# A fused linear-attention and feed-forward kernel on one core: the reciprocals of the denominators go through DRAM instead of TensorE, and the order of the two gatings is swapped

## The chip, the cores and the metric

The kernel runs on one core of a Trainium2 chip. The metric is the device time of one execution in microseconds (us). The page and the rows below come from one profiled execution of the same kernel. PE is TensorE's matrix unit, PEld its weight loads, DVE is VectorE, ACT ScalarE, POOL GpSimd, and SP the engine that only issues transfers here.

## The reference

```python
x = L0_attn_x                                    # 8 x 512 x 128, float32
x = x + layernorm(attn(layernorm(x)))            # 16 heads of 64
x = x + layernorm(ffn(layernorm(x)))

def attn(x):
    q, k = elu(x @ Wq) + 1, elu(x @ Wk) + 1      # per head
    v, g = x @ Wv, sigmoid(x @ Wg + bg)
    kv, k_sum = k.T @ v, k.sum(tokens)           # per head
    z = 1 / clip(q @ k_sum, 1e-6)                # one number per head and token
    out = (q * SCALE) @ kv * z * g
    return out @ Wo

def ffn(x):                                      # per batch of 512 tokens
    xr, xk = mu * x + (1 - mu) * x_shifted_by_one_token
    return sigmoid(xr @ W_r.T) * (relu(xk @ W_k.T) ** 2 @ W_v.T)
```

## The kernel before

All data of one batch element (512 tokens, 128 channels) fits on the chip, and the eight batch elements go through a software pipeline. Every engine has its order written out by hand: `first()` for batch 0, `body(b, par, two)` for batches 1 to 6 (a loop over pairs in the middle), and `final()` for batch 7 and the drain. Engines meet only at counting semaphores, through `need(engine, semaphore, batch, per batch, n)`.

In `body(b)` TensorE works on three batches at once. For batch b it makes the key products (`project_k`, eight of 128 tokens by 512 columns), the key-by-input sums (`add_ktx`), the query products (`project_q`), the first gate products (`project_g`), the small products `ktv` and the `denominators`. For batch b-1 it makes the rest of the gate products, the `numerators` (q times kv) and the output products (`project_out`). For batch b-2 it makes the feed-forward part (`tail_x2`, `tail_k`, `tail_r`, `tail_v`, `tail_mix`). Every large product is three matmuls (`split_matmul`, lines 266 to 268), because each float32 operand is split into a rounded part and a rest: ACT rounds (`k_hi` line 838, `o_hi` line 876), POOL makes the rests (`k_lo` line 1694, `o_lo` line 1700). For a key or query product ACT makes an exponential (`e`) and DVE combines it with the PSUM bank (`elu_k`, `elu_q`); two banks of `ybank` alternate, so the next product but one waits for that.

How the reciprocals reach the data: `denominators` (line 411) puts the 16 heads on four groups of 32 rows, 512 tokens long. DVE clips them (`den`). TensorE transposes `den` so that tokens lie on rows (`transpose_den`), DVE takes the reciprocals there and splits them in two parts (`zt`), TensorE transposes them back (`transpose_z`), ACT copies them (`take_z`), and eight products with a 0/1 matrix (`broadcast_z`, line 433) set each head's row on the 64 rows of its channels, in two banks that alternate. DVE multiplies each into the gate:

```python
def gate_z(b, c, banks):           # th = (1 + tanh) * z          line 1307
def gate_numerator(b, c, banks):   # o  = th * numerators         line 1313
```

In `body` the eight `gate_z` stand between the `elu_k`, and the eight `gate_numerator` between the `elu_q`. `tail_mix` transposes the feed-forward result `mix_t` back before its layernorm; `tail_r` and `tail_v` are one float32 matmul of 512 columns each.

## Time and profile before

| what | value |
|---|---|
| median of 3 runs | 385.91 us (385.75 to 386.58) |
| the profiled execution | 385.74 us, of which the span of instructions is 383.9 us |
| granted TensorE clock, mean | 0.993 |
| busy: PE, DVE, ACT, POOL | 95%, 73%, 71%, 60% of the span |
| denominators of batch 0, of batch 7 | start at 33.96 us, at 337.91 us |

The table is read so: the profiled execution is the one that the rows describe, its own time is 1.84 us above its span, and it lies 0.17 us below the median. The stretch from one batch's denominators to the next's is called an interval below. There are seven, and they hold 303.95 us.

### The profile page before, as it was taken

The numbers are of one execution on the slowest core, as the hardware profiler recorded it, in microseconds if no ns is written. First come the engines' busy times: TensorE is split into PE (matmuls) and PEld (weight loads), VectorE is DVE, ScalarE is ACT, GpSimd is POOL, SyncE is SP. The second block draws the span as 40 slices with busy tenths as digits, with TensorE's granted clock in tenths as the row PEclk, the third lists the DMA queues.
The fourth block names the chain that finished last, engine by engine and source line by source line (L and its number), as shares of the span: only waits on it lengthen the run. The fifth ranks groups of instructions, "written<-read, shape, count | busy, mean of one in ns | idle before, by whom it ended". The sixth has DMA issues, their size and how long they took to land.

```text
span 383.9 us, 6945 instructions
## 1 busy us (share of the span) xinstructions
PE 365.3 (95%) x1955; PEld 245.3 (64%) x1955; DVE 280.8 (73%) x708; ACT 271.8 (71%) x484; POOL 230.6 (60%) x252
## 2 busy tenths in 40 slices
PE   6999999999999999999999999999999999999963
PEld 4776766676566666676656776667656776674541
DVE  5786687389865888569865898658875886578665
ACT  6977975579576994588765995589756995649422
POOL 2563477545955667645865657656765676626843
PEclk9999999999999999999999999999999999999988
DMA  7600101000001100020000200020000100002001
GB/s 258 173 1 3 56 0 46 11 1 3 0 1 33 53 0 1 2 83 0 0 0 0 82 0 0 0 82 3 1 2 0 55 3 1 2 0 56 1 1 55
DMA packets 16509, 10.23 MB, mean 27 GB/s; under 512 B 2017, under 2 KB 15841, under 8 KB 16482
## 3 DMA queue, kind: packets, MB, share of 16 engines
q1 hardware_dynamic: 15808, 9.51, 8.4%
q10 hardware_dynamic: 674, 0.40, 0.3%
q8 instruction: 12, 0.20, 0.2%
q14 instruction: 15, 0.12, 0.1%
HBM read 7.81 MB, written 2.10 MB: 26 GB/s over the span
## 4 chain that ended last, share of the span: by engine, by line
PE 91%; DVE 5%; ACT 2%; issue 1%; POOL 1%; DVEq 0%; ACTq 0%; POOLq 0%
PE bank L266 21%; PE bank L268 19%; PE bank L267 19%; PE bank L451 8%; PE bank L272 5%; PE bank L411 4%; PE bank L433 4%; PE bank L374 2%; PE bank L482 2%; PE bank L491 2%; PE bank L486 2%; PE bank L290 1%; ACT e L832 1%; DVE k L1258 1%; PE bank L503 1%
## 5 line engine op out<-in xcount | busy, mean ns | idle before, releaser
L1694 POOL TENSOR_TENSOR k_lo<-k,k_hi 128x512 fp32r<-128x512 f32 x64 | 81.7, 1299 | 40.2 <-ACT k_hi L838 40.0
L1700 POOL TENSOR_TENSOR o_lo<-gate_out,o_hi 128x512 fp32r<-128x512 f32 x64 | 81.4, 1285 | 37.3 <-ACT o_hi L876 37.1
L846 ACT ACTIVATE e<-bank,minus 128x512 f32<-128x512 f32 x64 | 43.0, 682 | 36.0 <-PE bank L268 35.7
L266 PE MATMUL bank<-xt_hi,whi 128*128 128x512 f32 x128 | 57.5, 449 | 0.1
L1264 DVE SCALAR_TENSOR_TENSOR q<-e,bank 128x512 f32<-128x512 f32 x64 | 42.6, 682 | 19.7 <-ACT e L846 18.0
L857 ACT ACTIVATE gate_out<-bank,bias 128x512 f32<-128x512 f32 x64 | 43.8, 688 | 11.2 <-PE bank L268 10.9
L1258 DVE SCALAR_TENSOR_TENSOR k<-e,bank 128x512 f32<-128x512 f32 x64 | 42.4, 685 | 11.3 <-ACT e L832 8.8
L268 PE MATMUL bank<-xt_hi,wlo 128*128 128x512 f32 x128 | 50.6, 396 | 0.0
L267 PE MATMUL bank<-xt_lo,whi 128*128 128x512 f32 x128 | 50.5, 395 | 0.0
L1313 DVE TENSOR_TENSOR gate_out<-gate_out,bank 128x512 f32<-128x512 f32 x64 | 41.5, 679 | 10.5 <-PE bank L451 10.4
L876 ACT ACTIVATE o_hi<-gate_out 128x512 fp32r<-128x512 f32 x64 | 39.1, 627 | 9.2 <-DVE gate_out L1313 7.7
L1307 DVE SCALAR_TENSOR_TENSOR gate_out<-gate_out,bank 128x512 f32<-128x512 f32 x64 | 41.7, 681 | 5.0 <-PE bank L433 5.0
L832 ACT ACTIVATE e<-bank,minus 128x512 f32<-128x512 f32 x64 | 42.0, 683 | 3.3 <-PE bank L268 2.9
L838 ACT ACTIVATE k_hi<-k 128x512 fp32r<-128x512 f32 x64 | 38.3, 628 | 3.9 <-DVE k L1258 2.5
L266 PEld LDWEIGHTS bank<-xt_hi,whi 128*128 128x128 f32 x128 | 24.1, 188 | 18.9 <-issue 6.4
L451 PE MATMUL bank<-q,kv 64*64 64x512 f32 x256 | 34.6, 614 | 0.2 <-DVE gate_out L1307 0.2
L266 PE MATMUL bank<-whi,xt_hi 128*128 128x512 f32 x64 | 26.7, 417 | 3.1 <-DVE k L1258 3.1
L1656 POOL TENSOR_TENSOR rstd<-var_eps,power 128x4 f32<-128x4 f32 x28 | 28.3, 1010 | 2.2
L266 PE MATMUL bank<-o_hi,whi_o 128*128 128x512 f32 x64 | 29.5, 460 | 0.0
L268 PEld LDWEIGHTS bank<-xt_hi,wlo 128*128 128x128 f32 x128 | 24.0, 188 | 5.7
L267 PEld LDWEIGHTS bank<-xt_lo,whi 128*128 128x128 f32 x128 | 24.3, 190 | 5.2 <-issue 1.9
L266 PE MATMUL bank<-k_hi,xn_hi 128*128 128x512 f32 x64 | 26.6, 415 | 0.0
(139 smaller groups left out, 708.7 us busy)
## 6 DMA issues: line engine op xcount, KB each, us to landing
x_res<-in_L_attn_x_dram SPq DMA_DIRECT2D x8, 256.0 KB, 3.2
x_in<-in_L_attn_x_dram SPq DMA_DIRECT2D x7, 256.0 KB, 2.9
out_dram<-y_out SPq DMA_DIRECT2D x6, 256.0 KB, 2.4
cst<-in_consts_dram SPq DMA_DIRECT2D x1, 640.0 KB, 5.4
tail<-in_L_attn_Wk_dram SPq DMA_DIRECT2D x1, 512.0 KB, 5.1
tail<-in_L_attn_Wq_dram SPq DMA_DIRECT2D x1, 512.0 KB, 5.8
tail<-in_L_attn_Wg_dram SPq DMA_DIRECT2D x1, 512.0 KB, 6.9
tail<-in_L_attn_Wv_dram SPq DMA_DIRECT2D x1, 512.0 KB, 7.7
```

What stands on the lines that cost most here:

```text
L266: pe.matmul(dst, s_hi, m_hi, start=start, stop=False)
L267: pe.matmul(dst, s_hi, m_lo, start=False, stop=False)
L268: return pe.matmul(dst, s_lo, m_hi, start=False, stop=stop)
L451: mm = pe.matmul(banks[row][D * col:D * col + D, :], kv[rows, j, :], q[rows, j, :], start=True, stop=True, tile_position=(D * row, D * col ...
L832: act.activation(e[:, i % RING, :], kbank(b, i)[:, :], ACT.Exp, bias=minus1[:, 0:1]).then_inc(ek_ready, 1)
L846: act.activation(e[:, c % RING, :], ybank[c % 2][:, :], ACT.Exp, bias=minus1[:, 0:1]).then_inc(eq_ready, 1)
L857: act.activation(th[:, c, :], gbank[c][:, :], ACT.Tanh, bias=bias[:, c:c + 1], scale=0.5).then_inc(th_ready, 1)
L1258: dve.scalar_tensor_tensor(k[:, i % RING, :], e[:, i % RING, :], 1.0, kbank(b, i)[:, :], ALU.min, ALU.max).then_inc(k_ready, 1)
L1264: dve.scalar_tensor_tensor(q[:, c, :], e[:, c % RING, :], 1.0, ybank[c % 2][:, :], ALU.min, ALU.max).then_inc(q_ready, 1)
L1307: dve.scalar_tensor_tensor(th[:, c, :], th[:, c, :], 1.0, banks[c % 2][:, :], ALU.add, ALU.mult).then_inc(gz_ready, 1)
L1694: pool.tensor_tensor(k_lo[:, i % RING, :], k[:, i % RING, :], k_hi[:, i % RING, :].bitcast(F32), ALU.subtract).then_inc(klo_ready, 1)
L1700: pool.tensor_tensor(o_lo[:, c % RING, :], o[:, c, :], o_hi[:, c % RING, :].bitcast(F32), ALU.subtract).then_inc(olo_ready, 1)
```

## The change

The reciprocals leave TensorE. `denominators` now writes all 16 heads on 16 rows, once for each quarter of the tokens (four column groups of 32, 128 tokens each), as 32 small matmuls where there were eight. DVE clips and inverts a 128 by 128 tile (`recip`). SP (`spread_z`) stores it with four transfers to a DRAM tensor `z_all`, waits until they have landed, and reads it back with eight transfers of 256 KB that set each head's row on 64 partitions of a tile `z`. `transpose_den`, `transpose_z`, `broadcast_z` and `take_z` go.

The gates are applied in the other order: `gate_numerator` first (gate times numerators, from PSUM), then `gate_z` (times `z`, both operands in SBUF). The numerators of batch b-1 all stand in the key stretch of `body(b)`, in `ybank[2:4]` and in the banks of the output and the feed-forward products (`dbank`, `sbank`), alternately. The gate products use three banks, and three of them, instead of two, stand ahead of the denominators. `tail_r` and `tail_v` swap stationary and moving operand (`token_product`, four matmuls of 128 columns), so their result lies with tokens on rows, and `tail_mix` goes; its layernorm reads `mix_t` in SBUF. The orders of all engines are written anew.

```diff
-        gbank = [ybank[n] for n in (0, 1, 3, 0, 1, 3, 1, 3)]
+        gbank = [(ybank[0], ybank[1], abank[1])[c % 3] for c in range(NC)]
...
+        den, recip = sb("den", [P, P]), sb("recip", [P, P])
+        z = sb("z", [P, NC, T])
+        z_all = nc.dram_tensor("z_all", (H, T), F32).ap()
...
+            def spread_z(b):
+                need(sp, recip_ready, b, 1, 1)
+                for t in range(NT):
+                    sp.dma_start(z_all[:, P * t:P * t + P], recip[DW * t:DW * t + H, :]).then_inc(z_out, 16)
+                need(sp, z_out, b, 16 * NT, 16 * NT)
+                for i in range(QUADS):
+                    for s in range(2):
+                        sp.dma_start(z[D * s:D * s + D, 2 * i:2 * i + 2, :],
+                                     z_all.rearrange("(c s) n -> s c n", s=2)[s:s + 1, 2 * i:2 * i + 2, :]
+                                     .to_broadcast([D, 2, T])).then_inc(z_in[i], 16)
...
                 load_residual(b - 1, 1 - par)
+                spread_z(b)
                 if two:
                     store(b - 2)
...
                 elif i < 2:
-                    need(pe, th_ready, b, NC, (4, 7)[i] - NC)
+                    need(pe, th_ready, b, NC, (7, 8)[i] - NC)
...
-                need(pe, o_ready, b, NC, -1)
-                for half in range(2):
-                    for j in range(4):
-                        c = 4 * half + j
-                        mm = pe.matmul(ybank[2][DW * j:DW * j + DW, :], ksum_w[:, c, :], q[:, c, :],
-                                       start=half == 0, stop=half == 1, tile_position=(0, DW * j),
+                need(pe, gn_ready, b, NC, -1)
+                for c in range(NC):
+                    for t in range(NT):
+                        mm = pe.matmul(ybank[2][DW * t:DW * t + DW, 0:P], ksum_w[:, c, :], q[:, c, P * t:P * t + P],
+                                       start=c == 0, stop=c == NC - 1, tile_position=(0, DW * t),
                                        skip_group_check=True)
                 mm.then_inc(den_ready, 1)
-            def transpose_den(b):
-                need(pe, den_out, b, 1, 1)
-                transposes(ybank[2], lambda t: den[:, P * t:P * t + P]).then_inc(den_tr, 1)
-            def transpose_z(b):
-                need(pe, zt_ready, b, 1, 1)
-                transposes(ybank[2], lambda t: zt[:, t, :, :].bitcast(F32)).then_inc(z_tr, 1)
-            def broadcast_z(b, c, banks):
-                if isinstance(b, int) and b == 0 and c == 0:
-                    pe.wait_ge(sel_ready, 1)
-                if c == 0:
-                    need(pe, z_ready, b, 1, 1)
-                elif c == 1:
-                    need(pe, th_ready, b, NC, NC)
-                else:
-                    need(pe, gz_ready, b, NC, c - 1)
-                pe.matmul(banks[c % 2][:, :], sel[:, c, :], z[:, :], start=True, stop=True).then_inc(zb_ready, 1)
-            def numerators(b, p, banks, spare=0):
+            def numerators(b, p, banks, other=False):
                 if p == 0:
                     need(pe, kv_ready, b, 2, 2)
-                    if spare == 0:
-                        need(pe, gz_ready, b, NC, NC)
-                    else:
-                        need(pe, th_ready, b, NC, NC)
-                        need(pe, z_ready, b, 1, 1)
+                    need(pe, q_ready, b, NC, NC)
+                    need(pe, den_out, b, 1, 1)
+                elif other:
+                    need(pe, x1_ready, b, NT, 0)
+                    need(pe, mix_ready, b, 1, -1)
+                    if isinstance(b, int) and b == 0:
+                        pe.wait_ge(wm_ready, 2)
+                    if p == 3:
+                        need(pe, gn_ready, b, NC, 4)
+                elif isinstance(b, int) and b == B - 1:
+                    need(pe, th_ready, b, NC, 6)
+                    need(pe, gn_ready, b, NC, 2 * p - 2)
...
+            def token_product(dst, n, src, tiles_of):
+                for t in tiles_of:
+                    mm = pe.matmul(dst[:, P * t:P * t + P], src[:, P * t:P * t + P], wm_t[:, n, :], start=True, stop=True)
+                return mm
             def tail_r(b):
                 need(pe, relu_ready, b, 1, 1)
-                pe.matmul(sbank[:, :], wm_t[:, 0, :], xr, start=True, stop=True).then_inc(mr_ready, 1)
+                token_product(sbank, 0, xr, range(NT)).then_inc(mr_ready, 1)
             def tail_v(b):
                 need(pe, kact_ready, b, 1, 1)
                 need(pe, rt_ready, b, 1, 1)
-                pe.matmul(sbank[:, :], wm_t[:, 2, :], k_act[:, :], start=True, stop=True).then_inc(mv_ready, 1)
-            def tail_mix(b):
-                need(pe, mix_ready, b, 1, 1)
-                transposes(sbank, lambda t: mix_t[:, P * t:P * t + P]).then_inc(mix_tr, 1)
...
-            def take_z(b):
-                need(act, z_tr, b, 1, 1)
-                need(act, zb_ready, b, NC, 0)
-                act.activation(z[:, :], ybank[2][:, :], ACT.Copy).then_inc(z_ready, 1)
...
             def take_den(b):
                 need(dve, den_ready, b, 1, 1)
-                need(dve, den_tr, b, 1, 0)
-                dve.tensor_scalar(den[:, :], ybank[2][:, :], 1e-6, None, ALU.max).then_inc(den_out, 1)
+                dve.tensor_scalar(den[:, :], ybank[2][:, 0:P], 1e-6, None, ALU.max).then_inc(den_out, 1)
             def reciprocals(b):
-                if isinstance(b, int) and b == 0:
-                    dve.wait_ge(zt_zero, 1)
-                need(dve, den_tr, b, 1, 1)
-                cols = ybank[2][:, :].rearrange("p (t g w) -> p t g w", t=NT, w=DW)
-                recip = cols[:, :, :, 8:12]
-                dve.reciprocal(recip, cols[:, :, :, 0:4]).then_inc(zt_step, 1)
-                need(dve, zt_step, b, 2, 1)
-                need(dve, z_tr, b, 1, 0)
-                dve.tensor_copy(zt[:, :, :, 0:4], recip).then_inc(zt_step, 1)
-                need(dve, zt_step, b, 2, 2)
-                dve.tensor_tensor(zt[:, :, :, 4:8], recip, zt[:, :, :, 0:4].bitcast(F32),
-                                  ALU.subtract).then_inc(zt_ready, 1)
-            def gate_z(b, c, banks):
-                need(dve, zb_ready, b, NC, c + 1)
+                need(dve, den_out, b, 1, 1)
+                need(dve, z_out, b, 16 * NT, 0)
+                dve.reciprocal(recip[:, :], den[:, :]).then_inc(recip_ready, 1)
+            def gate_numerator(b, c, banks):
                 need(dve, th_ready, b, NC, c + 1)
+                need(dve, num_ready, b, QUADS, c // 2 + 1)
                 dve.scalar_tensor_tensor(th[:, c, :], th[:, c, :], 1.0, banks[c % 2][:, :],
-                                         ALU.add, ALU.mult).then_inc(gz_ready, 1)
-            def gate_numerator(b, c, banks):
-                need(dve, gz_ready, b, NC, c + 1)
-                need(dve, num_ready, b, QUADS, c // 2 + 1)
-                dve.tensor_tensor(o[:, c, :], th[:, c, :], banks[c % 2][:, :], ALU.mult).then_inc(o_ready, 1)
+                                         ALU.add, ALU.mult).then_inc(gn_ready, 1)
+            def gate_z(b, c):
+                need(dve, gn_ready, b, NC, c + 1)
+                need(dve, z_in[c // 2], b, 32, 32)
+                dve.tensor_tensor(o[:, c, :], th[:, c, :], z[:, c, :], ALU.mult).then_inc(o_ready, 1)
...
             def moments_mix(b):
-                need(dve, mix_tr, b, 1, 1)
+                need(dve, mix_ready, b, 1, 1)
                 need(dve, n3_ready, b, NT, 0)
-                moments(lambda t: sbank[:, P * t:P * t + P], stats3, mv3, st3, var3, b)
+                moments(lambda t: mix_t[:, P * t:P * t + P], stats3, mv3, st3, var3, b)
```

The orders at three places. On PE, in `body(1)` before, where batch 1's key products (`whi,xt_hi` and its rests) begin and `z,sel` is `broadcast_z`:

```order
L433 MATMUL bank<-z,sel 128x512
L266 MATMUL bank<-whi,xt_hi 128x512
L267 MATMUL bank<-wlo,xt_hi 128x512
L268 MATMUL bank<-whi,xt_lo 128x512
L266 MATMUL bank<-whi,xt_hi 128x512
L267 MATMUL bank<-wlo,xt_hi 128x512
L268 MATMUL bank<-whi,xt_lo 128x512
L433 MATMUL bank<-z,sel 128x512 x2
L266 MATMUL bank<-whi,xt_hi 128x512
L267 MATMUL bank<-wlo,xt_hi 128x512
L268 MATMUL bank<-whi,xt_lo 128x512
```

The same place in the changed kernel, where `q,kv` are the numerators:

```order
L451 MATMUL bank<-q,kv 64x512 x4
L278 MATMUL bank<-whi,xt_hi 128x512
L279 MATMUL bank<-wlo,xt_hi 128x512
L280 MATMUL bank<-whi,xt_lo 128x512
L278 MATMUL bank<-whi,xt_hi 128x512
L279 MATMUL bank<-wlo,xt_hi 128x512
L280 MATMUL bank<-whi,xt_lo 128x512
L451 MATMUL bank<-q,kv 64x512 x4
L278 MATMUL bank<-whi,xt_hi 128x512
L279 MATMUL bank<-wlo,xt_hi 128x512
L280 MATMUL bank<-whi,xt_lo 128x512
```

The matmuls that spread the reciprocals are gone between the key products, and numerators stand there, which came behind all key products before.

On DVE, the key stretch of `body(6)` before, from the first gate to the last `elu_k` (`k<-e,bank`); `gate_out<-gate_out,bank` is `gate_z`:

```order
L1307 SCALAR_TENSOR_TENSOR gate_out<-gate_out,bank 128x512
L1258 SCALAR_TENSOR_TENSOR k<-e,bank 128x512 x2
L1307 SCALAR_TENSOR_TENSOR gate_out<-gate_out,bank 128x512 x2
L1258 SCALAR_TENSOR_TENSOR k<-e,bank 128x512 x2
L1307 SCALAR_TENSOR_TENSOR gate_out<-gate_out,bank 128x512 x2
L1258 SCALAR_TENSOR_TENSOR k<-e,bank 128x512 x2
L1307 SCALAR_TENSOR_TENSOR gate_out<-gate_out,bank 128x512 x3
L1258 SCALAR_TENSOR_TENSOR k<-e,bank 128x512 x2
```

In the changed kernel the same stretch, to the gate behind the first `elu_q`; `gate_out<-gate_out,bank` is now `gate_numerator`, and `gate_out<-gate_out,z` is `gate_z`:

```order
L1247 SCALAR_TENSOR_TENSOR gate_out<-gate_out,bank 128x512 x2
L1209 SCALAR_TENSOR_TENSOR k<-e,bank 128x512 x2
L1247 SCALAR_TENSOR_TENSOR gate_out<-gate_out,bank 128x512 x2
L1209 SCALAR_TENSOR_TENSOR k<-e,bank 128x512 x2
L1253 TENSOR_TENSOR gate_out<-gate_out,z 128x512 x4
L1209 SCALAR_TENSOR_TENSOR k<-e,bank 128x512 x2
L1247 SCALAR_TENSOR_TENSOR gate_out<-gate_out,bank 128x512 x2
L1209 SCALAR_TENSOR_TENSOR k<-e,bank 128x512 x2
L1247 SCALAR_TENSOR_TENSOR gate_out<-gate_out,bank 128x512 x2
L1215 SCALAR_TENSOR_TENSOR q<-e,bank 128x512
L1253 TENSOR_TENSOR gate_out<-gate_out,z 128x512
```

Eight gates and eight `elu_k` have become twelve gates and eight `elu_k`, and a `gate_z` reads two SBUF tiles.

On SP, the transfers of `body(6)` and the following ones before:

```order
L230 DMA x_in<-in_L_attn_x_dram 128x4x128
L235 DMA x_res<-in_L_attn_x_dram 128x4x128
L239 DMA out_dram<-y_out 128x4x128
L235 DMA x_res<-in_L_attn_x_dram 128x4x128
L239 DMA out_dram<-y_out 128x4x128
L235 DMA x_res<-in_L_attn_x_dram 128x4x128
```

And in the changed kernel, where `z_all<-recip` and `z<-z_all` are `spread_z`:

```order
L226 DMA x_in<-in_L_attn_x_dram 128x4x128
L231 DMA x_res<-in_L_attn_x_dram 128x4x128
L242 DMA z_all<-recip 16x128 x4
L246 DMA z<-z_all 64x2x512 x8
L235 DMA out_dram<-y_out 128x4x128
L231 DMA x_res<-in_L_attn_x_dram 128x4x128
L235 DMA out_dram<-y_out 128x4x128
L231 DMA x_res<-in_L_attn_x_dram 128x4x128
```

Twelve transfers for each batch now stand between the loads of the inputs and the store of an earlier batch's result.

## Rows read from the trace of the kernel before

**Rows 1.** The page, parts 1 and 4: busy time; the chain that ended last.

```profile
PE 365.3 (95%) x1955; PEld 245.3 (64%) x1955; DVE 280.8 (73%) x708; ACT 271.8 (71%) x484; POOL 230.6 (60%) x252
...
PE 91%; DVE 5%; ACT 2%; issue 1%; POOL 1%; DVEq 0%; ACTq 0%; POOLq 0%
```

**Rows 2.** Windows: length; busy (count) of PE, PEld, DVE, ACT, POOL; clock; DMA share; GB/s.

```profile
207.10:251.16 44.06, 43.54 (x240) 29.32 (x239) 33.14 (x84) 32.79 (x59) 28.34 (x31) 1.00 0.06 18
...
294.96:337.91 42.95, 42.28 (x234) 28.12 (x233) 29.63 (x64) 32.02 (x57) 25.75 (x25) 1.00 0.05 13
337.91:363.30 25.39, 24.77 (x131) 14.64 (x130) 19.57 (x57) 17.10 (x33) 15.71 (x19) 1.00 0.08 22
363.30:383.90 20.60, 10.15 (x39) 6.89 (x38) 12.44 (x52) 5.51 (x14) 8.16 (x17) 0.88 0.09 26
```

**Rows 3.** Timeline of PE from 210 to 220 us: start, length, line, operation, count.

```profile
210.85 0.60 PE L272 MATMUL bank<-cst,den 128*128 128x128 f32 x4
211.28 0.60 PE L272 MATMUL bank<-cst,xn 128*128 128x128 f32 x4
...
214.95 0.39 PE L433 MATMUL bank<-z,sel 128*128 128x512 f32 x1
215.18 0.39 PE L266 MATMUL bank<-whi,xt_hi 128*128 128x512 f32 x1
...
216.57 0.62 PE L433 MATMUL bank<-z,sel 128*128 128x512 f32 x2
217.72 0.50 PE L266 MATMUL bank<-whi,xt_hi 128*128 128x512 f32 x1 [0.52 <-DVE k L1258]
...
219.22 0.88 PE L433 MATMUL bank<-z,sel 128*128 128x512 f32 x2
219.93 0.46 PE L266 MATMUL bank<-k_hi,xn_hi 128*128 128x512 f32 x1
```

**Rows 4.** Timeline of PE from 196 to 199 us.

```profile
196.25 1.02 PE L486 MATMUL bank<-tail,wm_t 128*128 128x512 f32 x2
197.20 1.16 PE L374 MATMUL bank<-wv_aug,ktx 128*64 128x66 f32 x32
198.28 1.09 PE L451 MATMUL bank<-q,kv 64*64 64x512 f32 x8
```

**Rows 5.** Groups by line and form: DVE, then PE.

```profile
L1313 DVE TENSOR_TENSOR gate_out<-gate_out,bank 128x512 f32<-128x512 f32 x64 | 41.5, 679 | 10.5 <-PE bank L451 10.4
L1286 DVE TENSOR_SCALAR den<-bank 128x512 f32<-128x512 f32 x8 | 5.5, 691 | 25.9 <-PE bank L411 25.9
...
L1295 DVE RECIPROCAL bank<-bank 128x64 f32<-128x64 f32 x8 | 4.5, 567 | 3.1 <-PE bank L272 3.1
...
L411 PE MATMUL bank<-q,ksum_w 128*32 128x512 f32 x128 | 15.4, 598 | 0.0
```

**Rows 6.** DMA issues with microseconds to landing; and one issue on SP.

```profile
x_in<-in_L_attn_x_dram SPq DMA_DIRECT2D x7, 256.0 KB, 2.9
out_dram<-y_out SPq DMA_DIRECT2D x6, 256.0 KB, 2.4
...
167.56 0.37 SPq L230 DMA_DIRECT2D x_in<-in_L_attn_x_dram  x1
```

**Rows 7.** The page, part 2: GB/s of the DMA engines in 40 slices.

```profile
GB/s 258 173 1 3 56 0 46 11 1 3 0 1 33 53 0 1 2 83 0 0 0 0 82 0 0 0 82 3 1 2 0 55 3 1 2 0 56 1 1 55
```

**Rows 8.** DVE and POOL around 25 us; then line 1694 over the whole trace.

```profile
24.57 1.22 DVE L1210 SCALAR_TENSOR_TENSOR gate_out<-wo_mean,gate_out 128x1024 f32<-128x1024 f32 x1
25.37 1.57 POOL L1694 TENSOR_TENSOR k_lo<-k,k_hi 128x512 fp32r<-128x512 f32 x1 [0.78 <-ACT k_hi L838]
...
L1694 POOL TENSOR_TENSOR k_lo<-k,k_hi x64: 1269/1297/1571, 14.6 to 318.7; 128x512 fp32r<-128x512 f32 x64
```

**Rows 9.** The chain that ended last, from 376 us on.

```profile
376.33 0.43 DVE mix_t L1420
376.81 0.45 PE bank L499 x2
```

539 lines of the change are left out of this document (246 added, 293 removed).

## The prediction

> **What bounds the kernel now.** I read the busy shares and the chain first. PE is busy for 95% of the span, and the chain that ended last runs over PE for 91% of it [rows 1]. The next busiest engine, DVE, stands at 73%. So a microsecond taken off PE's queue is a microsecond of the kernel, as long as no other engine steps in. The windows then tell where. Each interval (one denominators to the next) is 44.06 us with 43.54 us of PE busy, and next to it 33.14 us of DVE, 32.79 of ACT and 28.34 of POOL [rows 2]. PE is the limit in every interval, at the full clock. It is so no longer in the last 20.60 us, where PE is busy for half the time.
>
> Last I read PE's timeline inside an interval for what the change takes out, by starts and not by the lengths shown, since matmuls overlap. Four transposes take 0.43 us (210.85 to 211.28). A `broadcast_z` takes 0.23 us (214.95 to 215.18). Two key products take 1.39 us (215.18 to 216.57), so one large product is 0.70 us. And the broadcasts wait: the pair at 216.57 lets PE go on at 217.72, 1.15 us later where 0.46 would do, and the pair at 219.22 holds it for 0.71 us. That is 0.69 + 0.25 = 0.94 us of waiting for DVE in an interval [rows 3].
>
> **What PE loses and gains.** Removed in an interval: the transposes of `den`, of `zt` and of `mix_t` (three groups of one form, 3 x 0.43 = 1.29 us) and eight broadcasts (8 x 0.23 = 1.84 us), 3.13 us together. The first interval has no feed-forward part and so no `mix_t`: seven intervals give 7 x 3.13 - 0.43 = 21.5 us. The waits at the broadcasts go with them, 7 x 0.94 = 6.6 us.
>
> The denominators become 64 recorded matmuls of 128 columns where there were 16 of 512. The columns and the four concurrent groups stay, so the lower bound is today's 15.4 / 8 = 1.92 us [rows 5]. The upper bound is a price per matmul: 32 small ones of 66 columns take 1.08 us (197.20 to 198.28), 0.034 us each, so 64 take 2.2 us [rows 4]. I take 2.0, nearer the lower end, since 66 columns two groups wide already cost what their columns cost. That is +0.1 us, 7 x 0.1 = 0.7 us. `tail_r` and `tail_v` take 0.95 us each now (196.25 to 197.20) [rows 4]. As eight records of 128 columns they take at least 8 x 0.43 / 4 = 0.86 us by the transposes, which also load weights for every 128 columns [rows 3], and twice that if no load were hidden. I take no difference, as the nearer row says. The numerators only move.
>
> **What the other engines get.** DVE: the clip shrinks from 0.69 us to about a quarter, the reciprocals double from 64 to 128 columns (2 x 0.57 = 1.13 us) [rows 5], the two small splits go. The gates stay sixteen instructions of about 0.68 us. So DVE keeps about 33 us in an interval, and ACT loses `take_z`, a copy of one bank. If an interval shrinks to 40.5 us, DVE is busy for 81% of it and ACT for 80%. That is not yet a bound, but the margin is thinner than it was, and in one place it is gone: from the first key product to the first query product DVE now has 20 instructions (13.6 us at 0.68), while PE has eight key products, three numerators and four `add_ktx` there: 12 x 0.70 + 3 x 1.09 = 11.7 us [rows 3 to 5]. DVE's run shorter back to back, so the gap is between 0 and 1.9 us, and PE pays part of it as a wait for a bank. I take new waits of 0.6 us per interval, 4.2 us in all: nearer nothing than the upper end, since DVE can start on gates 0 and 1 before the first `elu_k` and PE has `add_ktx` to do meanwhile. The bounds are 0 and 2.4 us (the gap, and half a microsecond of a collision described below).
>
> **The way through DRAM.** It is hidden only if `z` is there in time. From the end of the denominators: clip and reciprocals 0.2 + 1.1 us, four stores issued at 0.37 us each, the last landing about 2.4 us after its issue as the result store does, so 5.3 us. Then eight reads at 0.37 us. The first pair should land about 2.9 us after its second issue, at 9.0 us [rows 6]. After that 512 KB per pair at 258 GB/s, the rate of the first slice of the kernel [rows 7], is 2.0 us each: 11.0, 13.0 and 15.0 us. The first use: ahead of it PE has five gate products, a transpose group, two numerators and four key products, 9 x 0.70 + 0.43 + 2 x 1.09 = 8.9 us, and the last key product then passes ACT and DVE (two instructions the size of a gate, 1.4 us): `gate_z` 0 at about 10.5 us, number 2 at 12. So the first pair is 1.5 us early and the second 1 us; the others are used 19 us in or later. I price it at nothing. SP stands at these waits until about 9 us; behind it queue the store of batch b-2 and the loads of x, which nobody needs for another ten microseconds or more (`moments_x` comes behind gate 4, the next `y_out` an interval later). A `gate_z` that waits for `z` would hold `elu_k` 4 and 5 on DVE, and through them key products 6 and 7.
>
> **The ends.** From the last denominators to the end of the last output product it is 25.39 us [rows 2]. PE loses 8 x 0.23 + 3 x 0.43 = 3.1 us there, but its last products wait for rounding (ACT) and rests (POOL) of one gate after another, and the four last gates now stand beside POOL's work. I take +0.6 us, between -2 and +2. In the very end the second transpose of `mix_t` (0.45 us and its wait) leaves a chain that goes DVE, PE, DVE [rows 9]: -0.7 us. The reordered start I take as nothing, within 0.5 us.
>
> **The sum:** 21.5 + 6.6 - 0.7 - 4.2 - 0.6 + 0.7 = 23.3 us. The profiled execution took 385.74 us (0.17 below the median): 385.74 - 23.3 = 362.4 us.
>
> **A collision that speaks against it.** Today every gate reads one operand from PSUM. The new `gate_z` reads two from SBUF. The trace has one long DVE instruction of that kind, line 1210 (24.57 to 25.79 us), and the POOL instruction that started during it took 1.57 us; the 64 of its line have a median of 1.297 us and a minimum of 1.269, and this one is the maximum [rows 8]. One event of +0.27 us, and POOL is the one that paid. The Trainium skill has a rule for this: "SBUF — State Buffer", section "Who interferes with whom", says that a VectorE instruction with two SBUF inputs contends with a GpSimd instruction that reads SBUF, and that the second to issue is blocked until the first is done. The row agrees in kind. By the row a gate costs POOL 0.27 us, 2.2 us in an interval, which POOL's slack of 12 us takes. By the rule a gate could also wait for a whole POOL instruction, 1.3 us.
>
> **Rivals.** (A) *The gates wait for POOL, and DVE becomes the bound.* POOL would be busy 28.3 of 40.5 us, 70%; a gate that finds it busy waits half an instruction, 0.65 us: 8 x 0.7 x 0.65 = 3.6 us, and DVE comes to 36.6 of 40.5 us. If two thirds reach PE it is 2.4 us in place of my 0.6: +12.6 us, 375 us; with all of it 383 us. For it: line 1210's neighbour. Against: gates 0 to 3 come when POOL has finished two key rests and the next waits for ACT. This is the mechanism that the rule quoted above from the Trainium skill names; the numbers here are the rows'. Chance 0.22.
>
> (B) *`z` comes late* (the other side). 64 partitions read the same row of DRAM, and no transfer of the trace does that. The price is the lateness of the second pair, once per interval, since the gates hold the key stretch. The gain is 23.3 / 7 = 3.3 us per interval, so it decides from the second pair landing at 15.3 us in place of 11. If every pair took four times as long, 8.1 us, the first would land at 15 and the second at 23 us, 11 us late: 362 + 77 = 440 us. At twice, 4.1 us, the pairs land at 11 and 15 us, 3.1 us late: 384 us. For it: nothing was shown. Against: the eight reads name 128 pieces of 2 KB each, no smaller than those of the loads. Chance 0.11, of which 0.07 slower than before.
>
> (C) *No new waits and a shorter last stage:* 362.4 - 4.2 - 2.6 = 355.6 us, at the least 353. Chance 0.12.
>
> (D) *The new order loses what the removal gives,* by waits in several queues together: within 2 us of 385.7. Chance 0.05.
>
> **How the numbers follow.** My forecast, 362.4 us with 357 to 369 around it, has the remaining 0.50. The range of 354 to 380 us takes in that case, A and nearly all of C, and leaves out about 0.15. A measurement of this kernel can tell 0.2% (0.8 us) from no change. Faster by more: 0.50 + 0.22 + 0.12 and 0.04 of B and D, 0.88. Within it: 0.03. Slower: 0.09.
>
> **What would show it.** PE's timeline: intervals of about 40.5 us, no line for `sel`, denominators at 1.9 to 2.2 us. DVE: `gate_z` of 0.68 us; longer ones that end with a POOL instruction are rival A. The waits of DVE on a transfer into `z`: none if I am right, and the landing of `z` between 8 and 15 us after the denominators. The windows: PE's busy share in an interval still 98%. I am wrong if DVE waits for `z` in every interval, or if PE's idle time before key products grows beyond 2 us.

## The result, and the profile of the changed kernel

The changed kernel takes **363.49 us** (median of 4 executions, 360.85 to 366.67) where the kernel before took 386.25 on the same chip: ratio 0.9379, 95% interval 0.9314 to 0.9444, against a forecast of 362.4. The ratio compares means of fast executions; the one of 366.67 us counts as slow and is left out of it. The profiled execution is the shortest one, 360.85 us, with a span of 359.0. The executions lie further apart than those of the kernel before, and a good part of the experiments went into why.

The page, parts 1 and 2 (busy time; 40 slices of PE and of its granted clock):

```profile
PE 339.1 (94%) x2271; PEld 243.0 (68%) x2271; DVE 287.4 (80%) x691; ACT 268.8 (75%) x476; POOL 241.8 (67%) x252
...
PE   5999999999999999999999999999999989997753
...
PEclk9999999999999999999999999999999999999996
```

Windows from one denominators to the next, to the end of the last output product (its last matmul starts at 338.82 us) and to the end (columns as in [rows 2]):

```profile
35.84:73.56 37.72, 37.39 (x257) 26.22 (x257) 28.20 (x51) 27.68 (x48) 27.12 (x20) 1.00 0.32 71
...
193.46:233.43 39.97, 39.97 (x280) 29.24 (x279) 33.61 (x82) 32.60 (x59) 29.48 (x30) 1.00 0.31 73
233.43:273.30 39.87, 39.87 (x279) 29.30 (x278) 33.79 (x82) 32.70 (x60) 29.64 (x30) 1.00 0.30 74
273.30:311.82 38.52, 37.31 (x264) 26.13 (x263) 32.55 (x70) 30.86 (x57) 28.32 (x28) 1.00 0.30 70
311.82:339.05 27.23, 22.95 (x174) 14.72 (x173) 20.69 (x49) 15.88 (x29) 16.74 (x17) 1.00 0.43 99
339.05:359.00 19.95, 9.69 (x43) 7.11 (x42) 11.62 (x48) 5.53 (x14) 7.35 (x16) 0.82 0.09 27
```

An interval of the loop went from 44.06 us with 43.54 of PE [rows 2] to 39.97 us, all of it PE: no wait is left. The first interval and the one that ends at the last denominators keep some (0.33 and 1.21 us without PE).

**Where the 24.9 us of span came from.** The seven intervals are 303.95 us before (33.96 to 337.91) and 275.98 now (35.84 to 311.82): 27.97 less. Of this, 2.10 us are only moved: two gate products (1.40) now stand ahead of the first denominators and one output product (0.70) behind the last. So the intervals gained 25.87 us: five of the loop 20.32 (about 4.1 each), the first 2.52, the last 3.03. The start lost 1.88 - 1.40 = 0.48 us and the stretch behind the last denominators 47.18 - 45.99 - 0.70 = 0.49. That is 25.87 - 0.48 - 0.49 = 24.90. The 0.49 are 1.14 lost up to the end of the last output product (27.23 - 0.70 against 25.39) and 0.65 gained behind it (19.95 against 20.60).

The instructions that the change put on DVE and those of POOL beside them (lines view: busy, mean ns), and the changed gate by itself (minimum, median, maximum):

```profile
L1632 POOL TENSOR_TENSOR k_lo<-k,k_hi 128x512 fp32r<-128x512 f32 x64 | 88.0, 1399 | 28.1 <-ACT k_hi L801 27.9
L1638 POOL TENSOR_TENSOR o_lo<-gate_out,o_hi 128x512 fp32r<-128x512 f32 x64 | 86.3, 1377 | 13.0 <-ACT o_hi L834 13.0
L1253 DVE TENSOR_TENSOR gate_out<-gate_out,z 128x512 f32<-128x512 f32 x64 | 54.5, 888 | 0.5 <-DMA z<-z_all 0.2
```
```profile
L1253 DVE TENSOR_TENSOR gate_out<-gate_out,z x64: 681/684/1801, 48.5 to 334.7; 128x512 f32<-128x512 f32 x64
...
  DMA z<-z_all: 0.2, 1
...
DMA to landing us min/median/max: 3.6/5.4/7.6
```

The gate's median is 684 ns and its mean 888: 64 x 0.204 = 13.1 us of being held, in 21 instructions of more than 750 ns, the longest at 1801 ns. The profile counts one wait of DVE for `z`, 0.2 us, in the last batch; in the two batches before, the third product starts 0.09 and 0.04 us late for the same reason. The margin can be worked out from the landing records of the reads; in us after the denominators begin:

```
                              pair 0 lands  product 0 starts   pair 1 lands  product 2 starts
loop, from 193.46                 11.0           12.9              13.3           14.1
end of the loop, from 233.43      11.7           12.7              14.0           14.1
from 273.30                       10.9           12.0              13.2           13.3
repeated (below), from 234.34     12.4           12.7              14.8           14.8
```

### The profile page after: what moved, and what is told of

It reads as the page before. It is cut to its first block and busy times, and to the rows that moved or that the text cites. A ratio compares the mean times of both kernels' runs of the same rounds, so it can differ in the third digit from the quotient of the medians.

```text
span 359.0 us, 7656 instructions
## 1 busy us (share of the span) xinstructions
PE 339.1 (94%) x2271; PEld 243.0 (68%) x2271; DVE 287.4 (80%) x691; ACT 268.8 (75%) x476; POOL 241.8 (67%) x252
## 5 line engine op out<-in xcount | busy, mean ns | idle before, releaser
L1632 POOL TENSOR_TENSOR k_lo<-k,k_hi 128x512 fp32r<-128x512 f32 x64 | 88.0, 1399 | 28.1 <-ACT k_hi L801 27.9
L1638 POOL TENSOR_TENSOR o_lo<-gate_out,o_hi 128x512 fp32r<-128x512 f32 x64 | 86.3, 1377 | 13.0 <-ACT o_hi L834 13.0
L1253 DVE TENSOR_TENSOR gate_out<-gate_out,z 128x512 f32<-128x512 f32 x64 | 54.5, 888 | 0.5 <-DMA z<-z_all 0.2
L278 PE MATMUL bank<-xt_hi,whi 128*128 128x512 f32 x128 | 53.7, 419 | 0.0
L820 ACT ACTIVATE gate_out<-bank,bias 128x512 f32<-128x512 f32 x64 | 42.1, 689 | 13.9 <-PE bank L280 13.5
L1247 DVE SCALAR_TENSOR_TENSOR gate_out<-gate_out,bank 128x512 f32<-128x512 f32 x64 | 40.8, 678 | 1.7 <-PE bank L451 1.7
L451 PE MATMUL bank<-q,kv 64*64 64x512 f32 x256 | 33.0, 608 | 0.0
L278 PE MATMUL bank<-whi,xt_hi 128*128 128x512 f32 x64 | 29.0, 453 | 0.4 <-DVE k L1209 0.4
L1592 POOL TENSOR_TENSOR var_eps<-mv,eps 128x4 f32<-128x4 f32 x28 | 5.6, 199 | 33.3 <-DVE mv L1135 33.3
L278 PEld LDWEIGHTS bank<-whi,xt_hi 128*128 128x128 f32 x64 | 12.0, 187 | 23.1 <-DVE k L1209 15.1
```

The lines of the kernel that those rows point to most:

```text
L278: pe.matmul(dst, s_hi, m_hi, start=start, stop=False)
L820: act.activation(th[:, c, :], gbank[c][:, :], ACT.Tanh, bias=bias[:, c:c + 1], scale=0.5).then_inc(th_ready, 1)
L1247: dve.scalar_tensor_tensor(th[:, c, :], th[:, c, :], 1.0, banks[c % 2][:, :], ALU.add, ALU.mult).then_inc(gn_ready, 1)
L1253: dve.tensor_tensor(o[:, c, :], th[:, c, :], z[:, c, :], ALU.mult).then_inc(o_ready, 1)
L1632: pool.tensor_tensor(k_lo[:, i % RING, :], k[:, i % RING, :], k_hi[:, i % RING, :].bitcast(F32), ALU.subtract).then_inc(klo_ready, 1)
L1638: pool.tensor_tensor(o_lo[:, c % RING, :], o[:, c, :], o_hi[:, c % RING, :].bitcast(F32), ALU.subtract).then_inc(olo_ready, 1)
```

## Experiments

Kernels of one group here did not all run on one chip; each that ran several times is compared with the kernel before on its own chip (386.7 to 387.0 us there). The changed kernel itself was repeated on one of these chips only, beside `z` read once, the product with a constant and the moved products.

**The changed kernel again, and `z` read once.** The first is the changed kernel without an edit.

> The changed kernel once more, without an edit, as the base for the kernels run beside it. Its profiled execution was 2.5 us shorter than its other ones (360.85 against 363.4 to 363.6 us), and two explanations stand. Theory: PE spends a longer stretch of the last 22 us at 1.2 GHz in the others (mean clock 0.987 to 0.988 against 0.990); then the intervals from one denominators to the next are 39.9 to 40.0 us in every execution, and a slower profile would differ after the last denominators alone. Rival: the second pair of z, which landed only 0.1 to 0.8 us before its first use, comes late in the others; then intervals of 40.2 us and more, with DVE waiting for z. Expected median by either: 361 to 364 us.

The edit of the second:

```diff
                 load_residual(b - 1, 1 - par)
-                spread_z(b)
...
             load_residual(B - 1, 1)
-            spread_z(B - 1)
...
-                need(dve, z_out, b, 16 * NT, 0)
...
-                need(dve, z_in[c // 2], b, 32, 32)
+                if isinstance(b, int) and b == 0:
+                    dve.wait_ge(z_in[c // 2], 32)
```

> Left out: z is stored and read back for the first batch alone, and the later batches are gated with the first one's reciprocals; every instruction of PE, DVE, ACT and POOL stays. Theory (the way through DRAM is hidden): intervals of 39.9 to 40.0 us as in the changed kernel, and the whole at most 0.7 us shorter (the 0.2 us that DVE waited for z once, and transfers of x that no longer queue behind z). Rival (z is late in the executions that take 363.5 us): the median falls by 2 to 2.6 us to that of the best execution of the changed kernel, and the spread with it. Second rival (the 2 MB read per batch disturb the engines): intervals shorter by 0.3 us or more, 2 us and more in all.

The same kernel took **366.97 us** here (365.94 to 367.18, ratio 0.9474, 0.945 to 0.9497), slower than any time expected; with `z` read once **361.27** (360.63 to 364.32, ratio 0.9333, 0.931 to 0.9356). The profile of the repeated kernel shows where, in windows as above:

```profile
194.39:234.34 39.95, 39.95 (x279) 29.23 (x279) 33.61 (x82) 32.60 (x59) 29.46 (x30) 1.00 0.29 73
234.34:278.64 44.30, 41.61 (x279) 30.45 (x279) 35.65 (x82) 33.18 (x60) 29.29 (x30) 0.96 0.29 67
...
256.00:258.00 2.00, 2.00 (x6) 1.60 (x5) 1.57 (x3) 1.22 (x3) 1.75 (x2) 0.50 0.00 0
```

One interval, the last of the loop, takes 44.30 us. Its timelines of DVE, POOL and PE:

```profile
247.01 1.29 DVE L1253 TENSOR_TENSOR gate_out<-gate_out,z 128x512 f32<-128x512 f32 x2
249.19 3.36 DVE L1253 TENSOR_TENSOR gate_out<-gate_out,z 128x512 f32<-128x512 f32 x2 [0.88 <-DMA z<-z_all]
252.47 1.27 DVE L1209 SCALAR_TENSOR_TENSOR k<-e,bank 128x512 f32<-128x512 f32 x2
```
```profile
249.03 1.30 POOL L1632 TENSOR_TENSOR k_lo<-k,k_hi 128x512 fp32r<-128x512 f32 x1 [1.98 <-ACT k_hi L801]
250.70 1.30 POOL L1632 TENSOR_TENSOR k_lo<-k,k_hi 128x512 fp32r<-128x512 f32 x1 [0.37 <-ACT k_hi L801]
```
```profile
250.13 0.39 PE L280 MATMUL bank<-k_hi,xn_lo 128*128 128x512 f32 x1
253.20 0.49 PE L278 MATMUL bank<-whi,xt_hi 128*128 128x512 f32 x1 [2.69 <-DVE k L1209]
...
255.15 0.63 PE L279 MATMUL bank<-k_lo,xn_hi 128*128 128x512 f32 x1
255.58 0.63 PE L280 MATMUL bank<-k_hi,xn_lo 128*128 128x512 f32 x1
```

This is a chain of four links. The second pair of `z` lands at 14.8 us, and products 2 and 3 wait 0.88 us for it. In an undisturbed interval they run in a gap of POOL's; in the first profile, DVE and then POOL:

```profile
206.33 2.49 DVE L1253 TENSOR_TENSOR gate_out<-gate_out,z 128x512 f32<-128x512 f32 x4
```
```profile
203.88 2.53 POOL L1632 TENSOR_TENSOR k_lo<-k,k_hi 128x512 fp32r<-128x512 f32 x2 [1.11 <-ACT k_hi L801]
208.36 1.62 POOL L1632 TENSOR_TENSOR k_lo<-k,k_hi 128x512 fp32r<-128x512 f32 x1 [1.95 <-ACT k_hi L801]
```

The four products stand at 206.33 to 208.82 us, between the rests that end at 206.41 and begin at 208.36. Now a rest began at 249.03, before products 2 and 3, and these two take 3.36 us in place of 1.29. So the key activations behind them begin at 252.47, and key product 6 stands until 253.20: 3.07 us from the start of the matmul ahead, where 0.23 is usual. Last, PE's clock falls: PE goes on at 253.20 with products 0.23 us apart, and from 254.73 they begin 0.43 us apart; the granted clock is 0.50 from 256 to 258 us, 1.2 GHz in place of 2.4. The whole is 44.30 - 39.87 = 4.43 us. Of the 6.4 us between the two spans the rest is the start (first denominators at 36.74 us, not 35.84), 0.3 in the next interval and 0.7 behind the last denominators. With `z` read once the interval is 39.85 us: the rival of late `z` holds for that difference. The second rival, that the reads disturb the engines, does not: the four loop intervals before it take 39.97 us, as in the changed kernel. The executions of 363.4 us left no trace, so how much of each is this chain and how much the start stays open (in the profile of `z` read once the first denominators come at 39.43 us).

What made `z` late there: the reads of the first two pairs were issued in time, but the first landed 0.9 to 1.4 us later than in the two intervals before, and the fifth read took 1.72 us to issue, not 0.61. A 16 KB transfer of instructions falls into that stretch, and into none of the earlier ones in which `z` is read. That they belong together was not tried, but the other profiles show the same. In each of the seven others in which this transfer falls among the reads of that batch (the changed kernel's first one too), the read issued within half a microsecond of it takes 0.97 to 1.59 us. In the kernel with more work for PE (below) it comes behind the reads of that batch, and none of these takes more than 0.61.

**PE's work up and down.** Eight more, and eight fewer, products of 512 columns in an interval:

```diff
                 cols = slice(P * c, P * c + P)
+                pe.matmul(gbank[c][:, :], w_hi["g"][:, cols], xt_hi[par][:, :], start=True, stop=True)
                 split_matmul(gbank[c][:, :], w_hi["g"][:, cols], w_lo["g"][:, cols],
```
```diff
-                split_matmul(gbank[c][:, :], w_hi["g"][:, cols], w_lo["g"][:, cols],
-                             xt_hi[par][:, :], xt_lo[par][:, :]).then_inc(yg_ready, 1)
+                pe.matmul(gbank[c][:, :], w_hi["g"][:, cols], xt_hi[par][:, :], start=True, stop=False)
+                pe.matmul(gbank[c][:, :], w_hi["g"][:, cols], xt_lo[par][:, :], start=False, stop=True).then_inc(yg_ready, 1)
```

> Nothing is left out; each gate projection gets one more product of 512 columns, which the next one overwrites: 64 x 0.233 = 14.9 us of PE. Theory (PE is the bound in every interval): intervals of 41.8 us, all of it paid; and since five of the eight added products stand between the denominators and the first product with z, z has 1.2 us more time and no execution waits for it: 360.9 + 14.9 = 375.8 us, 375 to 377. Rival (PE has hidden slack or another engine is as full): less than 10 us more than the changed kernel, 368 to 372 us.

> Left out: the third of the three products of each gate projection (high half of x by low half of the weights), 64 x 0.233 = 14.9 us of PE less. Theory (z and the collision are the next limit): the first products with z come 1.2 us earlier against a z that comes no earlier, so the second pair is 0.4 to 1.1 us late in every interval, these products meet POOL's rests, and PE stops for 1.5 to 3 us in each: intervals of 39 to 42 us, 356 to 375 us in all, with DVE waiting for z in nearly every batch. Rival (PE alone is the bound): intervals of 38.1 us and 346 to 350 us.

The third kernel joins the second edit with `z` read once.

> Left out: two things that were left out apart before, the reading of z after the first batch and the third product of each gate projection (64 x 0.233 = 14.9 us of PE). With the latter alone and z on its way through DRAM the kernel took 370.34 us, with intervals of 38.6 to 43.7 us. Theory (late z and the product with z held behind POOL took what PE gave): with z there from the start no interval stops for 1.5 us or more, and the intervals take 38.1 us plus what DVE holds in the key stretch, 0 to 1.2 us: 38.1 to 39.3 us, 346 to 355 us in all. Rival (DVE itself is the next limit, z or not): intervals of 39.5 us and more, 358 us or more.

More work: **376.39 us** (one execution), as PE's bound says. Less work: **370.34 us** (one execution), longer than every execution of the changed kernel (360.85 to 367.18) although PE has 14.9 us less to do. Less work and `z` read once: **355.38** (353.67 to 357.53, ratio 0.9178, 0.9146 to 0.921), at the upper end of what was expected. Its first interval took 41.27 us, since the first batch's `z` still goes through DRAM there and came late. A loop interval of each, in this order, the second with the last of the loop:

```profile
159.77:201.60 41.83, 41.83 (x287) 30.75 (x287) 33.73 (x82) 32.76 (x59) 29.47 (x30) 1.00 0.30 70
```
```profile
116.12:155.93 39.81, 38.26 (x272) 27.68 (x271) 34.64 (x82) 32.49 (x59) 29.45 (x30) 1.00 0.31 75
234.31:277.99 43.68, 39.80 (x271) 28.77 (x270) 36.12 (x82) 32.98 (x59) 29.16 (x30) 0.96 0.30 68
```
```profile
115.84:154.28 38.44, 38.16 (x272) 27.69 (x271) 33.52 (x82) 32.42 (x59) 29.51 (x30) 1.00 0.08 22
```

The interval follows PE up by all of 1.86 us, and down by 1.53 when `z` is there, but by 0.16 when it is not. So `z` is the next limit: it arrives at a fixed time after the denominators, and its users had come 1.2 us closer. One loop interval of the second kernel took 38.57 us: there the second pair was 0.08 us late. In the three that took 39.8 us it was 0.2 to 0.3 us late, and the fourth product was held behind a rest, 1.79 us in place of 0.68.

The 0.33 us by which the third kernel's interval exceeds 39.97 - 1.86 = 38.11 stand before the first key product, and the wait that ends last there is one for ACT's gate activation, not for DVE:

```profile
122.05 0.49 PE L276 MATMUL bank<-whi,xt_hi 128*128 128x512 f32 x1 [0.28 <-ACT gate_out L818]
```

**What the collision costs, and where.** The product with a constant, the same products moved, and the second pair read later:

```diff
-                dve.tensor_tensor(o[:, c, :], th[:, c, :], z[:, c, :], ALU.mult).then_inc(o_ready, 1)
+                dve.tensor_scalar(o[:, c, :], th[:, c, :], 0.01, None, ALU.mult).then_inc(o_ready, 1)
```

> Left out: the second product multiplies by a constant in place of z, so that it reads one operand from SBUF and not two; it still waits for z, and the count of instructions stays. Theory (the collision with POOL is real but hidden behind PE): the 64 products fall from a mean of 888 ns to 690 or less, POOL's rests of k and o from 1399 and 1377 back to about 1300 and 1285 ns, DVE loses 12 us of busy time or more, and the intervals stay at 39.9 to 40.0 us; the whole is shorter by 0 to 1.5 us, all of it behind the last denominators, where DVE and POOL follow each other. Rival (what was rival A of the prediction, in a smaller size): part of the 13 us is on PE's path, the intervals fall by 0.3 us or more and the whole by 3 us or more.

```diff
                 gate_z(b - 1, 0)
-                gate_z(b - 1, 1)
-                gate_z(b - 1, 2)
-                gate_z(b - 1, 3)
                 elu_k(b, 4)
...
                 gate_numerator(b - 1, 7, (dbank, sbank))
+                gate_z(b - 1, 1)
+                gate_z(b - 1, 2)
+                gate_z(b - 1, 3)
                 elu_q(b, 0)
...
```

The same three move in `final`.

> Nothing is left out; DVE's products with z for channels 1 to 3 move behind the key and numerator work of their stretch. Theory: in the interval before the last denominators (38.5 us) PE waits 0.76 us before key product 5 and 0.97 us before the transposes of the feed-forward part because DVE does three of these products first; moved, those waits go (that interval 37.0 us), the other intervals stay at 39.9 to 40.0, and the second pair of z lands 3 us or more before its use in place of 0.1 to 0.8 us. The whole falls by 1 to 1.7 us. Rival: the rounding and rests of these channels come later and the output products wait for them, so nothing or up to 2 us is lost. If late z explains the executions of 363.5 us, this one falls by 2.5 us more.

```diff
-                for i in range(QUADS):
+                for i in (2, 0, 1, 3):
```

> Nothing is left out; the third pair of z is read first, so that the first and second pair land one place later: by the rows of the changed kernel at 13.4 and 15.7 us after the denominators begin, where the first four products with z begin at 12.9 and 14.1. Theory (the chain read in the interval of 44.3 us: a product that is late meets POOL's rests, is held until the rest is done, and the key activations behind it hold PE, whose clock then falls): every interval has two or more of these products at 1.6 us or longer, PE stops for 3 us or more in it, and the intervals take 43 to 45 us in place of 40: 385 to 398 us in all. Rival (only the lateness itself counts, 1.5 us in each interval): intervals of 41.5 us and 372 to 375 us. Second rival (DVE makes it up): 361 to 367 us.

With the constant: **362.54 us** (361.16 to 362.94, ratio 0.9358, 0.9332 to 0.9384); a loop interval stays at 39.95 us though DVE is busy for 30.45 of it and not 33.61. So what DVE pays is hidden where `z` is in time, as the first theory said. In the last interval of the loop `z` came late here too, 1.25 us for the second pair:

```profile
234.15:275.23 41.08, 40.05 (x279) 29.30 (x278) 31.72 (x82) 32.83 (x60) 28.98 (x30) 1.00 0.31 72
```
```profile
248.84 1.87 DVE L1253 TENSOR_SCALAR gate_out<-gate_out 128x512 f32<-128x512 f32 x2 [1.25 <-DMA z<-z_all]
```

The two products take 1.87 us and not 3.36, PE stops for 1.42 us and not 3.07, its clock stays at 1.00, and the interval takes 41.08 us where the repeated kernel, on the same chip and with less lateness, took 44.30. So there the second operand is on PE's path, and 3.2 of the 4.2 us between the two profiled executions are in this interval. The collision itself did not go, which the theory had not said:

```profile
L1253 DVE TENSOR_SCALAR gate_out<-gate_out x64: 416/420/1527, 49.8 to 335.2; 128x512 f32<-128x512 f32 x64
```

The product with a constant runs in 420 ns, is held up to 1527, and POOL's rests fall only to means of 1341 and 1312 ns.

The moved products: **394.2 us** (392.75 to 394.55, ratio 1.0184, 1.0156 to 1.0212), 27 us above the repeated kernel on the same chip. My theory fell: the edit was to save 1 to 1.7 us. `z` was there 4 us and more ahead of them; the products now met POOL at work. Timelines of DVE, POOL and PE, and the window of the interval:

```profile
144.18 4.06 DVE L1253 TENSOR_TENSOR gate_out<-gate_out,z 128x512 f32<-128x512 f32 x3
148.16 0.67 DVE L1215 SCALAR_TENSOR_TENSOR q<-e,bank 128x512 f32<-128x512 f32 x1
```
```profile
142.94 4.75 POOL L1632 TENSOR_TENSOR k_lo<-k,k_hi 128x512 fp32r<-128x512 f32 x3
147.65 6.05 POOL L1638 TENSOR_TENSOR o_lo<-gate_out,o_hi 128x512 fp32r<-128x512 f32 x4
```
```profile
148.88 0.50 PE L278 MATMUL bank<-xt_hi,whi 128*128 128x512 f32 x1 [1.80 <-DVE q L1215]
...
150.56 0.80 PE L278 MATMUL bank<-xt_hi,whi 128*128 128x512 f32 x1 [0.71 <-DVE q L1215]
```
```profile
123.85:168.52 44.67, 42.16 (x279) 30.18 (x278) 35.97 (x82) 32.61 (x59) 30.60 (x30) 0.96 0.28 67
```

Three products take 4.06 us, the query activation behind them is late, PE stops twice, and its mean clock in the interval is 0.96. The second pair read later: **405.58 us** (one execution), above the range expected, by the same chain in every interval (44.9 to 47.9 us in the loop, clock 0.93 to 0.96); DVE's own wait for `z` is 16.6 us in all, little more than a third of what was lost. The second pair, some 1.6 us late, cost 5 us an interval and more: lateness, being held, and the clock.

**Trying to mend it.** The reads cut by channel on 128 partitions; the reads of the first four channels one by one; the denominators one product earlier; and the last two together with two small edits (the feed-forward transposes of `final` behind the next `add_ktx`, and 24 idle products in `warm_end` for 14):

```diff
-                for i in range(QUADS):
-                    for s in range(2):
-                        sp.dma_start(z[D * s:D * s + D, 2 * i:2 * i + 2, :],
...
+                for c in range(NC):
+                    sp.dma_start(z[:, c, :], z_all[2 * c:2 * c + 2, :].rearrange("(s a) n -> s a n", a=1)
+                                 .to_broadcast([2, D, T])).then_inc(z_in[c // 2], 16)
```

> Nothing is left out; the eight reads of z are cut by channel (128 partitions of 2 KB each) and not by half a pair (64 partitions of 2 x 2 KB); count, bytes and order of use stay. Theory (512 KB of z take 2.3 us whatever their cut): the second pair still lands 13.3 to 13.7 us after the denominators begin and 14.8 in the batch that is disturbed, and the time stays at 361 to 367 us. Rival (the half-filled partitions hold the rate at 222 GB/s where x moves at 280 to 345): 1.5 to 1.9 us a pair, the second pair at 12 to 12.8 us, no wait for z left in any batch and no stop of PE in the interval that took 44.3 us; then every execution takes 360 to 361.5 us.

```diff
-                for i in range(QUADS):
+                for i, (c, n) in enumerate(((0, 1), (1, 1), (2, 1), (3, 1), (4, 2), (6, 2))):
                     for s in range(2):
-                        sp.dma_start(z[D * s:D * s + D, 2 * i:2 * i + 2, :],
+                        sp.dma_start(z[D * s:D * s + D, c:c + n, :],
...
-                need(dve, z_in[c // 2], b, 32, 32)
+                need(dve, z_in[c if c < 4 else c // 2 + 2], b, 32, 32)
```

> Nothing is left out; the first two pairs of z are read by single channels (128 KB a read), each with a semaphore of its own, so that a product with z waits for its channel and not for a pair. At 222 GB/s a channel takes 1.15 us: channels 0 to 3 land about 9.9, 11.0, 12.2 and 13.4 us after the denominators begin (the pairs land at 11.0 and 13.4 now) and are used at 12.9, 13.5, 14.1 and 14.7. Theory (the stop of the interval that took 44.3 us began with the second pair 0.9 us late): this interval falls to 39.9 to 40.5 us, DVE waits for z for less than 0.3 us in all, and every execution takes 360.5 to 362 us. Rival (issuing twelve reads costs SP more than the cut gains): landings no earlier, 361 to 367 us as now.

```diff
-                project_g(b, par, 0)
                 project_out(b - 1, 6)
                 project_out(b - 1, 7)
+                project_g(b, par, 0)
                 project_g(b, par, 1)
-                project_g(b, par, 2)
                 tail_attn(b - 1)
                 denominators(b)
+                project_g(b, par, 2)
...
+                take_attn(b - 1)
                 tanh_g(b, 0)
-                take_attn(b - 1)
```

> Nothing is left out, nothing is added; PE does the gate products 0 and 1 behind the output products 6 and 7, and gate product 2 behind the denominators, so that the way of z begins one product (0.70 us) earlier against its first use. Theory (lateness of the second pair sets the executions apart): its margin rises from 0.2 to 0.8 us to 0.9 to 1.5, the interval that took 44.3 us falls to 40 to 41.5 us (0.9 us late becomes 0.2), and the median falls to 361 to 363 us. Rival (output products 6 and 7 now wait for POOL's rests, or the transposes for the copy of the output): intervals of 40.3 us and more, 364 us or more.

> Nothing is left out; the reads by single channel and the order of the two kernels beside it together, with the transposes of the feed-forward part one product later in the interval before the last denominators, and ten more of the idle products (24 in place of 14) that keep PE busy while the last batch is normalised. Theory: intervals of 39.9 to 40.0 us in all executions; 0.7 us of the 0.97 us wait in the interval of 38.5 us goes; and PE, busy until 0.3 us before the last transposes in place of 2.6 us, keeps 2.4 GHz through the last feed-forward products, which took 3.4 us at 1.2 GHz: 1 to 1.7 us less. 358 to 360 us in all. Rival (the clock falls at the last products in any case, or the added ones delay the transposes): 360 to 361.5 us.

By channel on 128 partitions: **602.39 us** (600.07 to 605.34, ratio 1.5587), which neither theory had: a fifth of the rate. The DMA view of 43 to 75 us:

```profile
GB/s 0 23 51 51 51 51 51 31 33 51 51 51 51 51 46 51 49 49 51 46 51 46 51 49 49 51 46 51 49 49 49 49 51 46 51 49 49 49 49 51
...
q1 hardware_dynamic: 742, 1.50, 12.6%
```

The same view of the changed kernel, 196 to 214 us, where the reads of `z` fill the middle:

```profile
GB/s 0 0 0 13 16 16 17 11 0 0 0 187 341 246 223 223 219 232 223 228 223 209 241 219 218 237 209 228 219 219 228 201 289 345 346 344 246 68 0 0
```

Some 50 GB/s, with 12.6% of the 16 engines at work, is two of them; the access ahead of the broadcast has two rows. One by one on 64 partitions: **362.0 us** (360.94 to 363.34, ratio 0.9353, 0.9328 to 0.9378); channel 3 was late once more at the end of the loop, by 0.3 us, and that interval takes 41.08 us where 39.9 to 40.5 was expected; two of five executions lie above the 362 us expected. Denominators earlier: **363.13** (361.47 to 366.59, ratio 0.9419, 0.9378 to 0.946); its profile has 39.85 us there, but two of six executions took 366.5. Together: **362.37** (360.45 to 362.57, ratio 0.9355, 0.9329 to 0.9382), above both ranges expected, with that interval at 39.83. The two kernels with reads by channel took no more than 363.34 us in any of ten executions; the changed kernel itself was not run on their chip. The last is below the repeated kernel (0.9474) and not told apart from the changed kernel's first measurement (0.9379, 0.9314 to 0.9444). The small edits gave nothing: with the transposes moved, the first query product waits for DVE in their place (0.43 us of idle time at 295.77), and the clock fell with 24 idle products too, 1 us later counted from the last denominators. Windows of the last stage:

```profile
350.00:352.00 2.00, 1.68 (x5) 1.09 (x5) 1.59 (x4) 1.66 (x5) 0.00 (x0) 0.67 0.00 0
352.00:354.00 2.00, 2.00 (x12) 2.00 (x11) 0.56 (x2) 1.17 (x4) 1.27 (x1) 0.50 0.00 0
```

## Why the prediction was right, and where its steps were not

- **PE bounds the intervals.** Right: 14.9 us of PE more cost 15.5 in the profiled executions (376.39 against 360.85).
- **What PE loses (21.5 us) and the old waits (6.6).** Right: 3.13 + 0.94 = 4.07 us an interval were forecast, 4.1 came in the loop.
- **The denominators (-0.7).** Mis-sized: 64 matmuls of 128 columns begin at 193.46 and the next product at 195.34, 1.88 us, the lower bound. Cutting the same columns into four times as many matmuls cost nothing here.
- **New waits (-4.2).** Mis-sized: none in the loop; the first interval gained 1.1 us less than was due (2.52 of 3.64) and the last 1.0 less (3.03 of 4.07), 2.2 in all. PE's starts show 0.5 us of waiting for a rest of POOL's in the first, and 0.5 and 1.0 us for DVE in the last. The gap that I worked out for DVE's key stretch did not show in the loop, and not when PE got faster still: the 0.33 us of that kernel wait for ACT.
- **The last stage (-0.6), the end (+0.7) and the start (0).** Measured -1.14, +0.65 and -0.48: the end as forecast, the other two within the bounds given. In the last stage PE stood for 4.28 us (27.23 less 22.95 busy) where it had stood for 0.62, but only 0.49 of it for the rests that I named; 3.8 us are waits for the feed-forward part of the batch before, the longest two these:

```profile
325.32 0.66 PE L284 MATMUL bank<-cst,tail 128*128 128x128 f32 x4 [1.61 <-ACT tail L871]
...
333.62 1.13 PE L491 MATMUL bank<-wm_t,k_act 128*128 128x128 f32 x8 [1.00 <-ACT tail L856]
```

- **The sum.** 28.1 - 2.2 - 0.49 - 0.48 = 24.9 in place of 23.3, for one execution. The median lies 2.6 us above that execution, so that it met the forecast by two errors of opposite sign.
- **The way through DRAM at nothing.** Here the step failed. In the profile it holds to 0.2 us, and the landing times came out close (pair 0 forecast at 9.0 us after the denominators' end, measured 11.0 - 1.9 = 9.1; pair 1 at 11.0, measured 11.4), in part by luck: the reads began at 4.3 us and not 5.3, and then the first pair took 4.8 us and not 3.7. But the margin of the second pair was 0.6 to 0.8 us in the undisturbed batches and nothing in the last three, not 1; and I gave lateness a price one to one. Late by 0.88, it cost 4.43 us.
- **Rival A** was right as a mechanism: held products cost DVE 13.1 us in all, 1.6 a batch, mostly products 4 to 7. ACT's rounding waits for some of them (6.0 us in the profile), but PE in the loop for none. So the step to PE failed, two thirds of it being forecast, as long as `z` is in time. The rule of the Trainium skill quoted there, that the second to issue is blocked until the first is done, is borne out: the two products of 249.19 ended at 252.55, 0.55 us after the rest of 250.70 to 252.00, and in the first profile all 17 products of more than 900 ns end 0.55 us after one of POOL's rests. The changed kernel escapes through the gap in POOL's work; with three products moved out of it, it took 394.2 us.
- **Rival B** came in one interval of seven of the repeated kernel, with A behind it. **C** was right on the loop's waits alone, **D** not at all.

## What to carry over

A transfer that is "hidden" needs its margin compared with what one disturbed transfer costs, and with what its late user then runs into; measure several executions, since one profile can show the lucky case. Before a VectorE product gets two operands from SBUF, look up in the timeline whether GpSimd works at that very time; its place matters more than its length. When one engine's work is cut further, ask what arrives at a fixed time: here, with 14.9 us less work on PE, the one execution took 370.34 us and not 360.85 to 367.18.

## What was not expected of the hardware

- A VectorE product of two SBUF operands that met one of POOL's rests already running was held until its end: the longest took 1801 ns for 681 free. One with a single operand from SBUF was held as well (1527 for 416). The Trainium skill, "SBUF — State Buffer", "Who interferes with whom", names `tensor_scalar` among the operations that can enter a two-port mode and then contend; the trace agrees. That this one ran in such a mode is inferred from its 416 ns, where the clip of the same size out of PSUM took 691 [rows 5].
- The same 2 MB moved at some 220 GB/s as 64-partition reads and at 50 as two-row broadcasts. The Trainium skill, "DMA: Bandwidth & Descriptors", "Why a DMA increments its semaphore by 16 and not by 1", ties the number of engines to the slowest dimension of the access; two rows would be two engines of 16, by estimate 0.125, and the trace shows 0.126.
- After a stop of 3.07 us PE ran at 2.4 GHz for 1.5 us and then at 1.2 (granted clock 0.50, matmuls 0.43 us apart), and the interval lost 4.43 us, more than the stop. Behind the stop of 1.42 us in the kernel with the constant the granted clock stayed at 1.00, and that interval lost 1.2 us.
- Issuing a read of 256 KB to 64 partitions took SP 0.61 us, where 0.37 was taken from the loads of x [rows 6].
